# A ring of eight mask pieces, x1 kept on chip or stored late, and a reordered start

## What was changed

- The mask ring has 8 slots and not 12. x1 of pairs 6, 8, 10, 12 and 14 has buffers of its own on chip to the end; the odd pairs up to 13 go to DRAM as before, through one buffer; pairs 0, 2 and 4 lie where h2 of pairs 15, 14 and 13 will be and are stored in the loop bodies of pairs 14, 12 and 10. So 10 pairs and not 14 are stored and read back, and x1 of pair 15 uses the odd buffer.
- The tables arrive in bf16 in one transfer, with b2 and a bf16 identity in it. Bias, coefficients and scale arrive as one row; TensorE spreads it over the partitions by a matmul with ones, and ScalarE copies it out of PSUM.
- The first condition matrices are issued ahead of the first mask piece, one of them on ScalarE's queue. x1 of the first pair is added in two halves, each transposed as it comes, and the first differences wait for the first half alone.
- w_hi is copied by GpSimd and not by ScalarE; four of the eight weight transfers move into the first pair's loop body; VectorE's w_lo steps are spread wider.
- The second half of the int8 weights lands over the bias row and is widened over w_lo, after the last linear matmul.

```diff
-R = 12
+R = 8
 LEAD = 2
-X1_KEPT = PAIRS - 2
-W1_CHUNK = CHUNKS - 12
-W1_SLOT = W1_CHUNK % R
+
+
+
+ODD_STORED = tuple(range(1, LAST, 2))
+LATE_STORED = (0, 2, 4)
+LATE_BODY = {14: 0, 12: 1, 10: 2}
+ON_CHIP = (6, 8, 10, 12, 14)
+STORED = tuple(sorted(ODD_STORED + LATE_STORED))
...
+DVE_FIRST = (1, 13, 15)
+SIGNS_AHEAD = 4
...
-    return (t - LEAD) % STEPS in DVE_STEPS
+    return (t - LEAD) % STEPS in (DVE_STEPS if t >= STEPS + LEAD else DVE_FIRST)
...
-        x = [sb(f"x{q}", [P, L], F32) for q in range(2)]
+        x_odd = sb("x_odd", [P, L], F32)
+        x_keep = [sb(f"x_keep{i}", [P, L], F32) for i in range(len(ON_CHIP))]
...
+        x_late = [over("h2t", f"x_late{i}", [P, L], F32, (LAST - i) * 4 * L) for i in range(len(LATE_STORED))]
...
-            return x_pair2 if pair == 2 else x[pair % 2]
+            if pair in LATE_STORED:
+                return x_late[LATE_STORED.index(pair)]
+            return x_keep[ON_CHIP.index(pair)] if pair in ON_CHIP else x_odd
...
+            return back[:, STORED.index(pair), :] if pair in STORED else x_of(pair)[:]
...
-            load_mask(0)
             sp.wait_ge(tok_in, 16)
             sp.wait_ge(pool_const, 2)
-            for pair in range(2):
-                load_cond(pair, 0)
-                load_cond(pair, 1)
+            load_cond(0, 0)
+            load_mask(0)
+            load_cond(1, 0)
+            load_cond(1, 1)
+            load_w(0)
+            load_w(1)
             load_mask(1)
-            load_w(0)
             load_mask(2)
-            sp.dma_start(coef[:], coeff.rearrange("(a n) -> a n", a=1).broadcast_to([P, B])).then_inc(const_in, 16)
-            sp.dma_start(bias2[:], b2).then_inc(const_in, 16)
-            load_w(1)
             load_w(2)
             load_mask(3)
             load_w(3)
-            sp.dma_start(bias_row[:], bias.rearrange("(a n) -> a n", a=1).broadcast_to([P, L])).then_inc(bias_in, 16)
-            load_w(4)
-            load_mask(4)
-            load_w(5)
-            load_w(6)
-            load_mask(5)
-            load_w(7)
-            sp.dma_start(wsc[:], w_scale.rearrange("(a n) -> a n", a=1).broadcast_to([P, 1])).then_inc(scale_in, 16)
...
+                    if p == 0 and s in (1, 3, 5, 7):
+                        load_w(4 + s // 2)
...
-                        sp.wait_ge(sign_used, W1_CHUNK + 1)
+                    if s == 1 and p == LAST:
+                        sp.wait_ge(xb_sb, PAIRS)
...
+                    if n == 0:
+                        pe.wait_ge(x1_half, half + 1)
...
-                if s == 0:
-                    pe.wait_ge(xt_hi_sb, 2 * p + 2)
-                    pe.wait_ge(xt_lo_sb, 2 * p + 2)
+                if s == 0 or p == 0 and s == KC // 2:
+                    halves = 2 if p > 0 or s > 0 else 1
+                    pe.wait_ge(xt_hi_sb, 2 * p + halves)
+                    pe.wait_ge(xt_lo_sb, 2 * p + halves)
                 if c == 0:
                     wait(pe, s_sb, 2 * p + par - 1)
+                if c == 0 and p == 0:
+                    pe.wait_ge((const_sb, bias_sb)[par], 1)
...
+            def spread_row():
+                pe.wait_ge(ones_sb, 2)
+                pe.wait_ge(row_in, 16)
+                pe.matmul(dif[0][:, 1, 0:B + 1], ones_row[:], row[:, L:ROW], start=True, stop=True).then_inc(row_mm, 1)
+                for i in range(2):
+                    mm = pe.matmul(dif[1][:, i, :], ones_row[:], row[:, i * HALF:(i + 1) * HALF], start=True, stop=True)
+                mm.then_inc(row_mm, 1)
...
+                if LAST - b // 2 < len(LATE_STORED):
+                    act.wait_ge(late_stored[LAST - b // 2], 16)
...
-                if pair > 2:
-                    act.wait_ge(x1_stored[pair % 2], 16 * (pair // 2))
+                if pair % 2 == 1:
+                    wait(act, odd_stored, 16 * (pair // 2))
                 act.dma_start(x_of(pair)[:], x_rows[pair]).then_inc(x_in_s[pair % 2], 16)
...
-            def store_x1(n):
+            def store_odd(n):
                 act.wait_ge(xb_sb, n + 1)
-                act.dma_start(x1_dram[n], x_of(n)[:]).then_inc(x1_stored[n % 2], 16)
+                act.dma_start(x1_dram[n], x_of(n)[:]).then_inc(odd_stored, 16)
+
+            def store_late(i):
+                act.wait_ge(xb_sb, LATE_STORED[i] + 1)
+                act.dma_start(x1_dram[LATE_STORED[i]], x_late[i][:]).then_inc(late_stored[i], 16)
...
+            act.dma_start(table[:], tables).then_inc(table_in, 16)
+            act.dma_start(row[:], consts).then_inc(row_in, 16)
+            act.wait_ge(tok_in, 16)
+            act.wait_ge(pool_const, 2)
+            v = act.value_load(tok[0:1, 1:2], min_val=0, max_val=NCOND - 1)
+            act.dma_start(cond[0][rows_of(1), rows_of(1)], cond_w[v]).then_inc(cond_in[0], 16)
+            load_x(1)
             act.dma_start(eye[:], t_eye).then_inc(eye_in, 16)
-            act.dma_start(fwd_in[:], t_fwd).then_inc(fwd_land, 16)
-            act.dma_start(inv_in[:], t_inv).then_inc(inv_land, 16)
-            load_x(1)
+            act.wait_ge(row_mm, 1)
+            nc.scalar.activation(const[:], dif[0][:, 1, 0:B + 1], ACT.Copy).then_inc(const_sb, 1)
+            act.wait_ge(row_mm, 2)
+            nc.scalar.activation(bias_row[:].rearrange("p (n c) -> p n c", n=2), dif[1][:], ACT.Copy).then_inc(bias_sb, 1)
...
-                    if s == 15 and n < X1_KEPT:
-                        store_x1(n)
-                    if s == 7 and p == 0:
-                        store_x1(0)
-                    convert(STEPS * p + s + LEAD)
+                    if s == 15 and n in ODD_STORED:
+                        store_odd(n)
+                    if s == 7 and p in LATE_BODY:
+                        store_late(LATE_BODY[p])
+                    if p > 0 or s + LEAD >= SIGNS_AHEAD:
+                        convert(STEPS * p + s + LEAD)
...
-                        act.wait_ge(sign_used, CHUNKS - STEPS + 8)
+                        act.wait_ge(last_lin, 2)
                         integer_weights(s - 9)
...
+                        nc.vector.tensor_tensor(x_of(0)[:, 0:HALF], x_of(0)[:, 0:HALF], y[:, 0:HALF], ALU.add)\
+                            .then_inc(x1_half, 1)
+                        nc.vector.tensor_tensor(x_of(0)[:, HALF:L], x_of(0)[:, HALF:L], y[:, HALF:L], ALU.add)\
+                            .then_inc(x1_half, 1)
+                        dve.nop().then_inc(top_sb, 1)
+                        dve.wait_ge(x1_half, 2)
...
+                    if p == 0 and s in (1, 2, 4, 6, 8, 11, 14):
+                        weights_low({1: 0, 2: 1, 4: 2, 6: 3, 8: 4, 11: 5, 14: 6}[s])
+                    if p == 1 and s == 0:
+                        weights_low(7)
...
+            for k in range(KC):
+                wait(pool, w_hi_sb, k)
+                pool.wait_ge(w_in[k], 16)
+                nc.gpsimd.tensor_copy(w_hi[:, k, :], w_raw[:, k, :]).then_inc(w_hi_sb, 1)
+            pool.wait_ge(late_stored[0], 16)
```

More of the change, by code:

```diff
@@ L29 @@
 CHUNKS = PAIRS * STEPS
-R = 12
+R = 8
 LEAD = 2
-X1_KEPT = PAIRS - 2
-W1_CHUNK = CHUNKS - 12
-W1_SLOT = W1_CHUNK % R
+ODD_STORED = tuple(range(1, LAST, 2))
[3 more added lines that the diff above has]
+STORED = tuple(sorted(ODD_STORED + LATE_STORED))
+FWD_AT, EYE_AT, B2_AT, INV_AT = 0, QT, QT + P // 2, QT + P // 2 + KC
+TABLE = INV_AT + TAU
+ROW = L + B + 1
 GAP = 104.0
@@ L50, with bf16_words @@
 DVE_STEPS = (1, 3, 4, 12, 13, 15)
+DVE_FIRST = (1, 13, 15)
+SIGNS_AHEAD = 4
+def bf16_words(a):
+    bits = np.ascontiguousarray(a, dtype=np.float32).view(np.uint32)
+    half = ((bits + 0x7FFF + ((bits >> 16) & 1)) >> 16).astype(np.uint16)
+    return np.ascontiguousarray(half).view(np.int32)
 def screen_tables():
@@ L98, in rows_of, with adaln_attn_ffn @@
     return slice(C * b, C * b + C)
-def adaln_attn_ffn(nc, x_in, itok, coeff, mask, cond_w, w2t, b2, wqt, w_scale, bias, t_fwd, t_inv, t_eye, out):
+def adaln_attn_ffn(nc, x_in, itok, mask, cond_w, w2t, wqt, consts, tables, t_eye, out):
     x_rows = x_in.rearrange("(n a) c t -> n (a c) t", a=2)
@@ L135, in adaln_attn_ffn @@
         cond = [sb(f"cond{q}", [P, P], F32) for q in range(2)]
-        coef = sb("coef", [P, B], F32)
-        bias2 = sb("bias2", [P, KC], F32)
+        const = sb("const", [P, B + 1], F32)
         tok = sb("tok", [1, B], I32)
-        fwd, inv = sb("fwd", [P, 2, QT], BF16), sb("inv", [P, 2, TAU], BF16)
-        eye16, ones = sb("eye16", [P, P], BF16), sb("ones", [P, 1], BF16)
+        table = sb("table", [P, TABLE], I32)
+        fwd = table[:, FWD_AT:FWD_AT + QT].bitcast(BF16).rearrange("p (c q) -> p c q", c=2)
+        eye16 = table[:, EYE_AT:EYE_AT + P // 2].bitcast(BF16)
+        bias2 = table[:, B2_AT:B2_AT + KC].bitcast(F32)
+        inv = table[:, INV_AT:INV_AT + TAU].bitcast(BF16).rearrange("p (c q) -> p c q", c=2)
+        ones = sb("ones", [P, 1], BF16)
         odd = sb("odd", [P, HALF], F32)
@@ L169, in adaln_attn_ffn @@
         both = over("odd", "both", [P, 1], BF16, 32 * 8)
```

(129 more changed lines are left out.)

29 lines of the change are left out of this document (10 added, 19 removed).

## The program it belongs to

```python
x = x + attn(einsum('bct,bcd->bdt', x, cond_weights[itok]))   # x1; x is (32, 64, 1024)
sign = 2 * mask - 1                                           # mask: 32 x 1024 x 1024 int32, 134 MB
h2 = einsum('bsi,oi->bso', x1, W) + b + einsum('bsi,bio->bso', x1, sign) * coeff
q = clip(round(h2 / (abs(h2).max() / 127)), -127, 127)        # one scale over all of h2
out = x1 + (q @ w_int.T) * scale + bias
```

## Baseline

| what | before |
|---|---|
| median time | 470.52 us (469.1 to 471.29, 3 runs) |
| profiled execution | 470.83 us, its span 469.0 us |
| PE busy | 452.7 us (97%) |
| ACT, DVE busy | 313.1 us, 312.6 us (67% each) |
| DMA | 173.07 MB, mean 369 GB/s; 407 to 424 GB/s in most slices of the loop |
| mask transfer (128 of 1024 KB) | 13.5 us from issue to landing, median |
| x1 stores (14 of 512 KB) | 7.5 us from issue to landing, median |
| last piece's matmuls, int8 layer's first, end | 401.2 us, 409.3 us, 469.0 us |

### Its profile

How to read it: one execution, slowest core, us unless ns; L and a number is a source line. 1 busy time by engine, 2 the same in 40 slices (tenths; PEclk the granted TensorE clock), 3 DMA queues, 4 the chain that set the end, 5 groups by cost and what they waited for, 6 DMA issues and landing times.

```text
span 469.0 us, 5906 instructions
## 1 busy us (share of the span) xinstructions
PE 452.7 (97%) x2075; PEld 317.8 (68%) x2082; DVE 312.6 (67%) x466; ACT 313.1 (67%) x385; POOL 3.8 (1%) x13
## 2 busy tenths in 40 slices
PE   6977999999999999999999999999999999999996
PEld 2445787868686868686868686878677888544442
DVE  1387758575757575857575757666667484778885
ACT  1479586867686868585858585868676768465662
POOL 2000000000000000000000000000000000000000
PEclk9979999999999999999999999999999999999999
DMA  8999999999999999999999999999999994993434
GB/s 296 376 418 417 420 414 422 413 424 414 413 410 407 411 395 414 369 419 405 409 402 405 409 412 403 408 404 414 408 412 369 321 383 201 352 364 136 172 141 181
DMA packets 32267, 173.07 MB, mean 369 GB/s; under 512 B 6242, under 2 KB 6370, under 8 KB 15842
## 3 DMA queue, kind: packets, MB, share of 16 engines
q1 hardware_dynamic: 27474, 156.27, 82.6%
q10 hardware_dynamic: 4752, 16.32, 9.0%
HBM read 156.85 MB, written 15.73 MB: 368 GB/s over the span
## 4 chain that ended last, share of the span: by engine, by line
issue 85%; PE 12%; DMA 1%; DVE 1%; POOL 0%; ACT 0%; ACTq 0%; POOLq 0%; DVEq 0%
PE dif L528 5%; PE lin L528 3%; PE ab L528 3%; DMA inv_in<-in_t_inv 1%; PE dif L520 1%; POOL h2t L1033 0%; ACT rnd L676 0%; DVE x L1017 0%; POOL inv L1030 0%; ACT acc L693 0%; ACTq L606 0%; ACTq L605 0%; DVE rnd L981 0%; DVE q L984 0%; POOLq L107 0%
## 5 line engine op out<-in xcount | busy, mean ns | idle before, releaser
L578 ACT ACTIVATE ring<-ring_i 128x1024 fp32r<-128x1024 int32 x160 | 163.6, 1051 | 66.5 <-DMA ring_i<-in_mask 65.7
L399 PE MATMUL dif<-ring,xs 128*128 128x512 f32 x512 | 175.2, 425 | 4.9 <-ACT ring L578 2.5
L399 PEld LDWEIGHTS dif<-ring,xs 128*128 128x128 f32 x512 | 89.3, 191 | 33.9 <-ACT ring L578 8.0
L417 PE MATMUL lin<-w_lo,xw 128*128 128x512 f32 x240 | 94.5, 394 | 0.0
L416 PE MATMUL lin<-w_hi,xw 128*128 128x512 f32 x240 | 94.3, 393 | 0.0
L418 PE MATMUL lin<-w_hi,xs 128*128 128x512 f32 x240 | 93.9, 391 | 0.0
L826 DVE TENSOR_SCALAR ring<-ring_i 128x1024 fp32r<-128x1024 int32 x96 | 65.9, 689 | 35.1 <-DMA ring_i<-in_mask 34.7
L417 PEld LDWEIGHTS lin<-w_lo,xw 128*128 128x128 f32 x240 | 45.2, 188 | 10.3
L418 PEld LDWEIGHTS lin<-w_hi,xs 128*128 128x128 f32 x240 | 45.2, 188 | 10.2
L416 PEld LDWEIGHTS lin<-w_hi,xw 128*128 128x128 f32 x240 | 45.2, 188 | 10.1
L833 DVE SCALAR_TENSOR_TENSOR h2t<-dif,coef,h2t 64x1024 f32<-64x1024 f32 x31 | 39.7, 1280 | 3.1 <-ACT h2t L584 2.4
(11 more groups left out here) (124 smaller groups left out, 456.9 us busy)
## 6 DMA issues: line engine op xcount, KB each, us to landing
ring_i<-in_mask SPq DMA_DIRECT2D x128, 1024.0 KB, 13.5
x<-in_x ACTq DMA_DIRECT2D x15, 512.0 KB, 7.9
back<-x_scratch SPq DMA_DIRECT2D x14, 512.0 KB, 10.0
out<-back SPq DMA_DIRECT2D x14, 512.0 KB, 2.7
x_scratch<-x ACTq DMA_DIRECT2D x13, 512.0 KB, 7.5
w_raw<-in_w2t SPq DMA_DIRECT2D x8, 512.0 KB, 15.7
w_words<-in_wqt SPq DMA_DIRECT2D x2, 512.0 KB, 9.8
cond<-in_cond_w SPq DMA_DIRECT2D x32, 16.0 KB, 9.5
```

Of the source, the lines that this page charges most:

```text
L399: mm = pe.matmul(dif[par][:, i, :], lhs, ring[:, t % R, i * HALF:(i + 1) * HALF], start=(c == 0), stop=(c == KC - 1))
L417: pe.matmul(lin[:, i, :], xw[:, k, :], w_lo[:, k, cols], start=False, stop=False)
L578: nc.scalar.activation(ring[:, t % R, :], ring_i[:, t % R, :], ACT.Copy, scale=2.0, bias=-1.0)\
```

## On the chip

The kernel now needs 1.3% more time.

The changed kernel takes 476.65 us (473.65 to 476.88, 5 runs), the kernel before 469.74 us on the same chip: a ratio of 1.0126, interval 1.0091 to 1.0162. It is slower by about 6 us. The profiled execution of the changed kernel is its fastest, 473.65 us with a span of 471.9 us, so its trace shows some 3 us of the loss, and the experiments have to place the rest. In two of the experiments one of the ten executions lies over 1.5% above the fastest (477.04 and 481.07 us): medians and ranges include it, the ratios leave it out.

The account below looks back on a forecast made before the run. The prediction took TensorE and the transfers as nearly balanced in the loop, with TensorE's own work bounding it soon after. It summed -5 + 1 - 4 + 0.5, about -7.5 us, to 463 us, range 455 to 472.

Parts of the forecast that it names:

- ring of eight mask slots: Mask ring: four transfers, not six; three remaining in flight, 3 MB or 7.5 us, should cover TensorE's uneven steps; 1 us charged.
- The other side that it named: Shallower ring runs dry when x or x1 transfers share engines: 1 us more per pair over 15, near 478 us; slower 0.18.
- What twelve slots' long landing meant: Loop masks: median 13.5 us from issue to landing means most of the ring is in flight, signs late because of bytes.
- Fewer stores: Full part of the loop: about 2.6 MB net less, some 6 us at 419 GB/s; counted 5 us, as TensorE bounds it.
- The start: Before the first difference: matrices first, x1 by halves, ScalarE freed, smaller tables bring it forward 3 to 5 us; counted 4.
- w_hi's move off ScalarE: At the start: ScalarE freed of w_hi, one part of bringing the first difference forward 3 to 5 us; not priced alone.
- A pace of TensorE's own: In the loop: TensorE's own work bounds it soon after the store gain, so 5 us is counted instead of some 6.
- The end: After the loop: 256 TensorE matmuls; fewer x1 to read back change nothing, later weight widening may cost 0.5 us.

## Looking back

### Why the prediction was wrong

The forecast was 463 us (455 to 472), faster; measured were 476.65 us, slower by 1.3%.

- **Main cause: the ring of eight mask slots.** Eight slots in place of twelve, and nothing else, took the kernel before from 470.27 to 478.27 us; the changed kernel with twelve slots and all stores put back took 468.22 us, against 476.65 with eight. Two tests from opposite ends give 8 to 9 us. The step of the prediction that failed is the one that let three transfers in flight, 7.5 us of supply, cover TensorE's uneven steps, and charged 1 us. The measured term is 8. In the trace of the kernel before with eight slots a slot goes round in 11.7 us, of which 3.8 pass between the first sign conversion and the next issue; 2.6 transfers were in flight on average, not three, and the rate in the twelve middle pairs fell from 408 to 400 GB/s. From one half pair to the next it swings between 369 and 417 GB/s (about 250 to 330 us), where twelve slots keep 403 to 414. That too few transfers in flight leave nothing to even out a late release is a reading that fits this; it was not tested by itself.
- **The other side that it named.** The prediction did name a ring that runs dry as the way to the other side, at 478 us, and gave it too little weight. That 478 is near the measured time is partly luck: it charged 15 us, 1 us a pair, against gains of 9, where the ring cost 8 in all, of which 3.7 us lie in the twelve middle pairs, and the gains were about 1 to 2.
- **What twelve slots' long landing meant.** That a mask took 13.5 us to land was read as a ring full of transfers waiting on the bytes, and so as deeper than it had to be. This holds down to ten slots: 470.30 us, no loss, with 9.7 us to land and 3.35 transfers in flight. It does not hold at eight. The landing time includes the queue (the first mask of the kernel before, with no other mask ahead of it, landed in 5.7 us), so it didn't tell how far the ring could shrink.
- **Fewer stores: 5 us forecast, 2 us or less measured.** With eight slots in the old kernel, keeping five x1 on chip and storing three late moved 478.27 us to 477.43, the ratio to before from 1.0171 to 1.013. The gain was to come through masks that arrive sooner; with eight slots they can't be asked for sooner, which is a reading of the round above and was not tested by itself.
- **The start: 4 us forecast, about 0 with eight slots.** The matrices were asked for before the masks, but in the profiled run their matmul started at 12.49 us and not 9.87, and TensorE's first product with mask signs at 24.83 us and not 24.39, since the spreading of the bias row and six warm-up matmuls came first on TensorE; the prediction priced the removed wait and not the matmuls that the change put in its place. How long these take differs from run to run: in a run with the same start (only a VectorE step further on was moved) they were faster, the matmul started at 9.40 us and the first product at 21.19, the 3 us earlier that were forecast. With the condition matmul ahead of them the first product came at 19.82 us and the kernel took 473.43 us, some 3 us less. That the new start, with the stall of the next point, comes out about even with eight slots is seen from the two halves: the ring, x1 and stores alone lose as much (ratio 1.013) as the whole change (1.0126), while with twelve slots and all stores the rest of the change gained 2.5 us (468.22 against 470.75).
- **A stall that the prediction didn't see.** VectorE's last w_lo step, the low part of the linear weights, was put behind a combination of the second pair, and TensorE waited 2.70 us for it and then ran over 3 us at half its clock. With the step moved up the second pair fell from 27.4 to 24.4 us and the time to 472.96 us; as that profiled run also had the faster start, the step's own share of the 3.7 us stays open. The sum took w_hi's move off ScalarE as a gain and never looked where w_lo would end.
- **What held.** A pace of TensorE's own bounds the loop soon: 23.03 us a pair, 276.4 us for the twelve in the middle, which took 281.3 before, so about 5 us could be won there. With twelve slots and the new start they took 277.1 us, but behind a second pair 7.6 us longer than before, and at the last difference 2.9 us were left. The end was untouched, 68 us from the last difference on in both kernels.

What stays open: whether the transfer engines themselves lose time with 2.6 masks in flight (their busy share is 1.00 there as well), or whether only the missing stock against uneven steps costs it, was not separated. Nor was the price of the three late stores by themselves.

### What to carry to other kernels

Before a ring is cut, measure the ring alone, at two sizes: here the loss was a step and not a slope, none from twelve slots to ten and 8 us from ten to eight. Neither the landing time nor the busy share of the transfers told where the step lies; the average number of transfers in flight (4.6, 3.35, 2.6) is the figure that a forecast should have worked out from the round, and set against the smallest that was seen to be enough. Memory taken from a prefetch ring to save traffic can cost more than the traffic. And when a producer's work moves to another engine, follow the last piece to its consumer: TensorE waited 2.7 us for one w_lo step of eight.

### What the runs showed of the hardware that was not expected

- The same program start ran at either level of TensorE's clock. In the changed kernel's profiled run six warm-up matmuls at 9.96 us took 2.74 us, 0.63 us each, and the condition matmul behind them 2.42; in the run with the earlier w_lo step, where the instructions up to there are the same, they took 1.47 us, 0.38 each, and 1.88. In the kernel before the same warm-up matmul takes 0.63 us at a granted clock of 0.50 (13.0 us) and 0.38 at 1.00 (14 us). The profile's granted clock itself reads 1.00 from 6.1 to 13.6 us in both runs, so here the level is read from the durations. The first differences lie 3.6 us apart (24.8 and 21.2 us). Whether this is what spreads the runs of these two kernels was not shown, nor what decides the level.
- GpSimd's copy of w_hi, 128x1024, took 1.04 to 1.50 us in the changed kernel, and up to 3.56 in the changed kernel with twelve slots (GpSimd's spans are rough), where ScalarE took 1.06 for one in the kernel before.
- The slices reach 424 GB/s in the kernel before and 427 with twelve slots in the changed one. By the Trainium skill, "DMA: Bandwidth & Descriptors", section Specifications, the fabric's ceiling is 435 GB/s, and the HBM's limit for a core is about 358 GB/s, reckoned as half of a stack's 716. The slices stay under the first and exceed the second; this kernel runs on one core alone.
